# ACT's copy and VectorE's remainder of the next tokens placed between the two halves of an expert block's rectified square

**Profile.** The page is one execution under the profiler, slowest core; times in us unless marked ns, Lnnn a source line. Parts: engine busy times, 40 slices in busy tenths (PEclk is TensorE's granted clock), DMA queues, the critical chain, the costliest instruction groups (busy, mean ns, idle before and its releaser), DMA issues.

```text
span 451.4 us, 12543 instructions
## 1 busy us (share of the span) xinstructions
PE 424.8 (94%) x4347; PEld 336.3 (75%) x4348; DVE 334.1 (74%) x625; ACT 294.3 (65%) x517; POOL 239.7 (53%) x358
## 2 busy tenths in 40 slices
PE   8889768999999999996999999999999999999996
PEld 8777525666666666665999999999999666666664
DVE  7987787898989888887666656666564788888723
ACT  2443546777777876785666666666664876786682
POOL 6082002666656665550577777767777547743220
PEclk9999989999999999999999999999999999999999
DMA  8492202335333553334355444555441442563020
GB/s 224 139 420 85 72 14 72 93 105 160 102 120 103 166 159 103 109 119 129 108 150 153 152 140 142 152 140 144 155 119 43 159 126 92 163 188 96 26 61 25
DMA packets 56323, 56.73 MB, mean 126 GB/s; under 512 B 6514, under 2 KB 46196, under 8 KB 55764
## 3 DMA queue, kind: packets, MB, share of 16 engines
q1 hardware_dynamic: 51060, 41.61, 31.5%
q0 software_dynamic: 4544, 9.35, 6.2%
q10 hardware_dynamic: 672, 5.15, 2.7%
HBM read 26.65 MB, written 16.59 MB: 96 GB/s over the span
## 4 chain that ended last, share of the span: by engine, by line
PE 83%; DVE 10%; issue 3%; ACT 1%; DMA 1%; SPq 1%; POOL 0%; DVEq 0%; POOLq 0%; ACTq 0%
PE pbank L1457 15%; PE obank L1312 12%; PE sbank L1337 12%; PE fbank L1255 7%; PE fbank L1143 4%; DVE maxes L1007 3%; PE fbank L1145 3%; PE fbank L1144 3%; PE tbank L1143 3%; PE wbank L1284 2%; PE tbank L1145 2%; PE tbank L1144 2%; PE sbank L1449 2%; PE pbank L1143 2%; PE wbank L1291 2%
## 5 line engine op out<-in xcount | busy, mean ns | idle before, releaser
L1007 DVE TENSOR_REDUCE maxes<-sbank 128x4 f32<-128x1024 f32 x128 | 156.7, 1224 | 42.3 <-PE sbank L1337 38.4
L765 ACT ACTIVATE probs<-tbank 128x1024 f32<-128x1024 f32 x128 | 130.8, 1022 | 65.7 <-PE tbank L1342 64.4
L572 POOL DMA_INDIRECT answers<-gathered,block_rows x78 | 84.7, 1085 | 44.1 <-ACT gathered L813 25.4
L541 POOL DMA_INDIRECT tagged<-X,place_of x64 | 62.8, 981 | 31.5 <-PE tbank L1342 16.9
L1457 PE MATMUL pbank<-down_w,probs 128*128 x624 | 76.2, 275 | 0.6 <-ACT gathered L813 0.6
L1337 PE MATMUL sbank<-k_bands,q_bands 31*128 31x256 f32 x512 | 64.7, 329 | 12.0 <-DVE maxes L1007 9.4
L1337 PEld LDWEIGHTS sbank<-k_bands,q_bands 31*128 31x128 f32 x512 | 38.8, 184 | 48.2 <-DVE maxes L1007 36.4
L1457 PEld LDWEIGHTS pbank<-down_w,probs 128*128 128x128 f32 x624 | 72.7, 192 | 0.8 <-issue 0.8
L1312 PE MATMUL obank<-probs,v_ones 128*32 128x256 f32 x1024 | 70.3, 393 | 0.0
L1342 PE MATMUL tbank<-q_bands,k_bands 32*128 32x256 f32 x512 | 64.7, 331 | 0.3 <-ACT probs L765 0.3
L1114 DVE TENSOR_TENSOR block_lo<-block_w,block_hi 128x512 fp32r<-128x512 f32 x39 | 27.0, 692 | 46.8 <-ACT block_hi L798 46.7
(11 more groups left out here) (193 smaller groups left out, 880.6 us busy)
## 6 DMA issues: line engine op xcount, KB each, us to landing
block_w<-in_w_up SPq DMA_DIRECT2D x39, 256.0 KB, 2.8
q_bands<-part_hi SPq DMA_DIRECT2D x32, 128.0 KB
k_bands<-part_hi SPq DMA_DIRECT2D x32, 128.0 KB
tagged<-q_bands ACTq DMA_DIRECT2D x1, 4096.0 KB, 12.2
gathered<-answers SPq DMA_DIRECT2D x16, 256.0 KB, 4.2
gathered<-tagged SPq DMA_DIRECT2D x30, 129.0 KB, 2.2
q_bands<-part_lo SPq DMA_DIRECT2D x16, 128.0 KB
k_bands<-part_lo SPq DMA_DIRECT2D x16, 128.0 KB
```

The costliest lines, as they stand in the source:

```text
L541: pool.indirect_dma_start(out=tagged, out_offset=bass.IndirectOffsetOnAxis(ap=place_of[:, k, tile:tile + 1], axis=0), in_=X[:, tile, :], i ...
L572: pool.indirect_dma_start(out=answers, out_offset=bass.IndirectOffsetOnAxis(ap=block_rows[:, (p - 1) % 4, k:k + 1], axis=0), in_=ys[:, (p ...
L765: nc.scalar.activation(probs[:, j % 4, :], tbank[:], ACT.Exp, scale=SCALE).then_inc(exps_ready, 1)
L1007: nc.vector.tensor_reduce(maxes[:, g // 2, :, 2 * pair:2 * pair + 2, g % 2].rearrange("p t q -> p q t"), sbank[:].rearrange("p (q t k) -> ...
```

**Starting point.**

| | us |
|---|---|
| median of the runs shown | 452.63 |
| the three runs | 452.11 to 454.68 |
| span of the profiled execution | 451.4 |
| PE matmul busy | 424.8 (94%) |
| PE weight load busy | 336.3 (75%) |
| VectorE busy | 334.1 (74%) |
| ACT busy | 294.3 (65%) |
| POOL busy | 239.7 (53%) |

**Reference program.**

```python
out = sq_relu(x_flat @ W_sh_up) @ W_sh_down
for e in range(E):
    h = sq_relu(x_flat @ W_up[e])
    out = out + combine[:, e:e + 1] * (h @ W_down[e])
```

**Change tried.** In a step of an experts' block ACT first rectified both halves of block `p` and then made `pair_hi` of block `p + 1`; now it rectifies the first half, makes `pair_hi`, and then rectifies the second half. VectorE first squared both halves and then made `pair_lo`; now it squares the first half, makes `pair_lo`, and squares the second. Nothing is added, and nothing is left out: the operations, their operands and the conditions on which each waits are the same.

```diff
                 if has(p):
-                    for k in range(2):
-                        act.wait_ge(block_up_done, p * 2 + (k + 1))
-                        wait_any(block_squared, p * 2 + (k - 1))
-                        nc.scalar.activation(block_relu[:, k, :], (t_half, (wbank[:], fbank[:]))[c % 2][k], ACT.Relu).then_inc(block_relu_ready, 1)
+                    block_relus(0)
                 if has(p + 1):
                     act.wait_ge(pair_turned, p + 2)
                     nc.scalar.activation(pair_hi[:].rearrange("p k d -> p (k d)"), s_half[0][:, 0:2 * P],
                                          ACT.Copy).then_inc(pair_hi_ready, 1)
+                if has(p):
+                    block_relus(1)
...
                 if has(p):
-                    for k in range(2):
-                        dve.wait_ge(block_relu_ready, p * 2 + (k + 1))
...
+                    block_squares(0)
                 if has(p + 1):
                     dve.wait_ge(pair_hi_ready, p + 2)
                     nc.vector.tensor_tensor(pair_lo[:].rearrange("p k d -> p (k d)"), s_half[0][:, 0:2 * P],
                                             pair_hi[:].bitcast(F32).rearrange("p k d -> p (k d)"),
                                             ALU.subtract).then_inc(pair_lo_ready, 1)
+                if has(p):
+                    block_squares(1)
```

More of the change, by code:

```diff
@@ L798, in step, with block_relus @@
                     nc.scalar.activation(block_hi[:, (c + 1) % 2, :], block_w[:, (c + 1) % 4, :], ACT.Copy).then_inc(block_hi_ready, 1)
+                def block_relus(k):
+                    act.wait_ge(block_up_done, p * 2 + (k + 1))
+                    wait_any(block_squared, p * 2 + (k - 1))
+                    nc.scalar.activation(block_relu[:, k, :], (t_half, (wbank[:], fbank[:]))[c % 2][k], ACT.Relu).then_inc(block_relu_ready, 1)
                 if has(p):
-                    for k in range(2):
-                        act.wait_ge(block_up_done, p * 2 + (k + 1))
-                        wait_any(block_squared, p * 2 + (k - 1))
-                        nc.scalar.activation(block_relu[:, k, :], (t_half, (wbank[:], fbank[:]))[c % 2][k], ACT.Relu).then_inc(block_relu_ready, 1)
+                    block_relus(0)
                 if has(p + 1):
@@ L1115, in step, with block_squares @@
                                             block_hi[:, (c + 1) % 2, :].bitcast(F32), ALU.subtract).then_inc(block_lo_ready, 1)
-                if has(p):
-                    for k in range(2):
-                        dve.wait_ge(block_relu_ready, p * 2 + (k + 1))
[L1120 to L1123, removed]
+                def block_squares(k):
+                    dve.wait_ge(block_relu_ready, p * 2 + (k + 1))
+                    if k == 0:
+                        wait_any(pair_down_done, p - 1)
+                    nc.vector.tensor_tensor(hr[:, c % 2, 2 * k:2 * k + 2, :].rearrange("p c m -> p (c m)"), block_relu[:, k, :],
+                                            block_relu[:, k, :], ALU.mult).then_inc(block_squared, 1)
+                if has(p):
+                    block_squares(0)
                 if has(p + 1):
```

**After the run.** Faster: a run takes 1.1% less time than it did.

| | before | after |
|---|---|---|
| median, 12 runs each on the same chip, us | 454.82 | 451.80 |
| range of these runs, us | 452.11 to 458.84 | 447.39 to 456.36 |
| ratio of the undisturbed runs, with its 95% interval | | 0.9893 (0.9853 to 0.9933) |
| span of the profiled execution, us | 451.4 | 450.1 |
| experts' stage in it (first up to the next score product), us | 140.5 | 135.7 |

The kernel is 1.07% faster, between 0.67% and 1.47%. On the 452.63 us shown ahead that makes 447.8 us, where 446.6 was forecast; the forecast ratio, 446.6 / 452.63 = 0.9867, lies inside the interval. The runs of both kernels scatter by 7 to 9 us, because PE's clock drops for a time in the first 90 us, in some executions longer than in others (after took 447.39 us at a mean clock of 0.990 and 456.36 at 0.956), and the ratio leaves out the runs in which it did so most.

A forecast was written before the change was run, and what follows sets the result against it. The prediction took PE in the experts' stage to be held by a chain ending in `pair_lo`. Entry 0.6 plus 37 steps 5.4 made 6.0 us, so 452.63 - 6.0 = 446.6 us; range of 8 in 10 from 445.8 to 450.1.

The forecast's parts named there:

- What bounds the kernel: Experts' stage: PE runs at the pace of a chain ending in `pair_lo`, 0.15 us a step above an unheld step.
- Entry: Step 0 of the experts' stage, where PE waits 1.53 us for `pair_lo` of block 1: gain 0.6 us.
- 37 steps: Steps from step 1's mark to the last block's: `pair_lo` about 0.6 us earlier leaves PE unheld; gain 5.4 us.
- the free step: Step 1 of the stage before, where nothing holds PE: 3.39 us mark to mark, taken as PE's own pace.
- What hides the rest: Later second rectification, copy and second square stay hidden: cover 0.5 us on ACT, over 1 us on PE.
- The floor of the loop: Rival: 0.09 us from down's last product to the mark is PE's own loop cost and stays; 449.9 us, chance 0.13.
- Neither rival: Two on POOL's scatters: POOL stays at today's pace, 451.0 us, chance 0.09; POOL gets slower, 462 us, chance 0.05.
- one of their signs: If POOL holds: its scatters follow each other without waiting for ACT, and ACT's copy waits for their landing.
- The busy share of weight loads: Rule weighed for PE in the stage: 29.25 of 30.00 busy, so 2.5% free, 3.3 us, time 448.7 us.
- the range of 8 in 10: Whole kernel's time: from 445.8 us to the floor with some scatter, 450.1 us.
- the forecast's own: Range of the main forecast alone, which had chance 0.70: whole kernel's time from 445.8 to 447.6 us.

The follow-up runs named there:

- the second trace: The changed kernel, unaltered, run and traced once more: 451.92 us against 455.84 for the kernel before, ratio 0.990; stage 134.81 us.
- VectorE alone: The changed kernel with ACT's order put back, so only VectorE's new order, against the kernel before: ratio 0.9894; stage 135.14 us in its second trace.
- ACT's half by itself: The changed kernel with VectorE's order put back, so only ACT's new order, against the kernel before: 472.65 us against 457.52, ratio 1.033.
- the two added subtractions: The changed kernel with two subtractions of unused result put ahead of `pair_lo` on VectorE: 458.5 us in its one execution, step 3.58 us.

**Why the prediction was right, and where it was off.**

**What bounds the kernel.** Right. The busy share of PE (29.93 of 30.00) hid a stall of 0.14 us a step, and the starts showed it. After, PE is busy in 30.00 of 30.00 us from 230 to 260, which is all that the busy time has to say about a stage that lost 3.5% of its time. The constant distance from `pair_lo` to up was the telling sign: it is there in the four kernels whose step is 3.54 or longer and gone in all whose step is 3.41.

**Entry.** 0.6 forecast, 3.41 - 2.80 = 0.61 measured, of which 0.27 is ACT's half.

**37 steps.** 5.4 forecast, 131.09 - 126.05 = 5.04 measured. The term that was mis-sized is the free step. The prediction took the single free step of the trace, 3.39, and allowed less than 0.01 for its being a quick one. The loop of after has steps of 3.42, 3.39, 3.42 and 3.39 us in turn, 3.407 in the mean: the one free step was of the quick kind. The 5.4 stand for a step of (131.09 - 5.4) / 37 = 3.397, and 37 x 0.01 = 0.4 us is what the other 0.01 costs.

**What hides the rest.** Right. The second square follows `pair_lo` and nobody waits for it; PE's list of waits holds nothing from the loop.

**The floor of the loop.** It fell: down's last product to the mark is 0.23 in the loop, not 0.32.

**POOL.** Neither rival came, but one of their signs did. From block 24 on POOL's scatters no longer wait for ACT, and at the end ACT's copy waits for a landing and PE for the copy:

```profile
346.81 0.38 ACT L817 ACTIVATE gathered<-pbank 128x256 f32<-128x256 f32 x1 [2.02 <-DMA answers<-gathered,block_rows]
...
347.33 2.05 PE L1465 MATMUL pbank<-down_w,probs 128*128 x16 [1.40 <-ACT gathered L817]
```

In this execution 0.8 us of the gain is given back there, which the prediction did not have in its sum (it had these 0.6 us of waiting only as something that might go). With it the stage adds up: 0.61 + 5.04 - 0.80 = 4.85. In the second trace, without it, the stage is 140.5 - 134.8 = 5.7 us shorter, 0.3 from the forecast 6.0. POOL was equally late in both traces up to block 34, so its lag alone does not decide it; in the first, ACT's copy of that block too had to wait for a landing, and why those landings came later is open.

**The busy share of weight loads.** By that rule, which the prediction weighed (the Trainium skill, Perfetto Trace Analysis, section Identifying the Most-Contended Engine), 3.3 us of the loop could be had, by the prediction's estimate. The loop gave 5.04. Weight loads are busy 30.00 of 30.00 us in after, so the rule does see that the stage has come to its end, but it undersized what was left before, for the reason given: their records overlap too. Each lasts 0.19 us, and they start 0.11 apart:

```profile
267.55 0.19 PEld L1151 LDWEIGHTS tbank<-pair_lo,block_hi 128*128 128x128 f32 x1
...
267.66 0.19 PEld L1152 LDWEIGHTS tbank<-pair_hi,block_lo 128*128 128x128 f32 x1
```

**The range.** Measured 447.8 lies in the range of 8 in 10, and just outside the forecast's own, 445.8 to 447.6, which the interval of the measurement (446.0 to 449.6) overlaps. The upper end of that is rounded down: 0.03 us a step are 1.1 us, and 446.6 + 1.1 is 447.7.

**What to carry to other kernels.**

Where records overlap, an engine that reads as almost 100% busy can still be held in every step; look at the distance between starts, and at which operation ends a constant time ahead of the start that follows. Then order each feeding engine's queue by who is waited for first: here the subtraction that PE needs for the next block stood behind a square that PE needs a step later. Move the end of the chain first (VectorE alone gave nearly all of the gain), and don't move the link ahead of it alone: ACT's half by itself made the kernel 3.3% slower.

**What the runs showed of the hardware.**

**A POOL instruction that starts beside a square is held until the square is done.** The squares and `block_lo` have both inputs in SBUF. Of all scatters and type casts on POOL in the stage (117 of before, 117 of after) each lasts its usual time (0.97 and 0.18 us) where none of these VectorE operations is running at its start; where one is, it lasts longer by what is left of that operation less 0.12 us, within 0.03 in every case. Two scatters of after, with the square beside each:

```profile
266.46 1.26 POOL L572 DMA_INDIRECT answers<-gathered,block_rows  x1 [0.30 <-issue]
...
270.01 1.00 POOL L572 DMA_INDIRECT answers<-gathered,block_rows  x1 [0.30 <-issue]
```

```profile
266.20 0.68 DVE L1125 TENSOR_TENSOR probs<-block_relu 128x512 f32<-128x512 f32 x1
```

At 266.46 the square that began at 266.20 has 0.42 us to go, and the scatter takes 0.29 more than 0.97. At 270.01 the square of 269.48 has 0.15 to go, and the scatter takes 0.03 more; that another square starts under it, at 270.42, costs it nothing. The Trainium skill, SBUF — State Buffer, section Who interferes with whom, states that a VectorE instruction with two inputs in SBUF contends with a GpSimd instruction that reads SBUF, that their shared ports are an exclusive lock, and that the order of issue decides who blocks. The trace agrees where POOL comes second. Where VectorE comes second it does not: of these VectorE operations, 103 in after start under a running scatter or cast, and none lasts over 0.73 us, where the others take 0.68 to 0.69. In five of the other traces one scatter each starts within 0.04 us of such an operation and is not held either.

The prediction had looked at which operation lay under a scatter's end instead of its start. Beside the start of its long scatter (306.57 in the earlier trace rows, 1.47 us) there was no square but `block_lo`, which had 0.61 us to go:

```profile
306.49 0.69 DVE L1114 TENSOR_TENSOR block_lo<-block_w,block_hi 128x512 fp32r<-128x512 f32 x1 [1.44 <-ACT block_hi L798]
```

**A late queue can lock onto another engine.** POOL's own step takes some 3.24 us, less than PE's 3.41, so that it should win back a delay by 0.17 us a step. In after it doesn't. One of its steps in the late part:

```profile
320.34 0.50 POOL L563 TENSOR_TENSOR spare<-spare,relu_T 128x2 f32<-128x2 f32 x1
320.90 0.53 POOL L564 CAST block_rows<-spare 128x2 int32<-128x2 f32 x1
321.61 0.98 POOL L572 DMA_INDIRECT answers<-gathered,block_rows  x1 [0.17 <-issue]
```

VectorE beside it:

```profile
320.10 0.69 DVE L1118 TENSOR_TENSOR block_lo<-block_w,block_hi 128x512 fp32r<-128x512 f32 x1 [1.31 <-ACT block_hi L798]
320.71 0.68 DVE L1125 TENSOR_TENSOR probs<-block_relu 128x512 f32<-128x512 f32 x1
```

The addition, 0.21 us long when alone, starts beside `block_lo` and ends with it (320.84 and 320.79), and the cast behind it ends with the square (321.43 and 321.39). If it comes a little earlier, it gets past VectorE only then all the same, and in seven of the twelve late steps its first scatter starts 2.06 us behind ACT's copy. That this lock is what keeps it late is read from the rows. That the late part is gone when the two operations are one was measured; but that edit also makes POOL's step shorter, so it does not single out the lock.

**What stays open.** The delay itself begins in both kernels with one scatter, the second of block 24. In after it stands idle 0.86 us ahead of it, where the others have 0.30, and for no reason that the trace names:

```profile
304.51 1.49 POOL L572 DMA_INDIRECT answers<-gathered,block_rows  x1 [0.86 <-issue]
```

With the row numbers made in one operation the same scatter had 0.84. What it waits for is open.

**The clock.** In each traced execution PE's clock was at its lower level, 1.2 GHz, for some time in the first 90 us, mostly between 30 and 90, where PE is busy less than behind it (26.3 of 30 us from 60 to 90 in after, 29.55 from 90 to 120). In three it was so again in the first steps of the stage: with ACT's half alone, in the first trace with VectorE's half alone, and with the two added subtractions. How long it lasted differed from trace to trace with the same code: from 60 to 90 us the mean clock was 0.73 in one trace of after and 0.83 in the other. The start of the stage differed by 4.2 us, nearly as much as the change gave. The clock is most of that, though not shown to be all: the stage starts between 208.2 and 209.8 in the three traces with the least time at the lower level (about 7 us) and between 211.4 and 213.8 in the three with the most (20 to 24 us, after among them), so traces with equal times at the lower level still lie up to 2.2 us apart. A comparison of the two spans alone would have read this change as 1.3 us.
